# A vision-transformer layer on eight cores: gated tiles two slots later, the last pair's first products ahead of their gates, and work of the first pair moved from GpSimd to VectorE

## The edit

- There are three bias-tile buffers, not two.
- In the first pair, for every other unit (six of twelve), GpSimd makes only the near-key part of the bias tile, and VectorE adds the own-key part to the scores in PSUM, two additions of 98x98 per head.
- VectorE, not GpSimd, makes the low parts of the expert weights, one slot after ScalarE's high parts.
- The projection bias of the first two pairs is added to `h` at slot 21 instead of 10 and 16.
- First products of gated tiles start at slot 17 instead of 15 of the next pair, with the second products two slots later as well.
- In the last pair the first products run at slots 10 to 15, ahead of the gates: ScalarE empties them with a ReLU into `hid`, VectorE later multiplies `hid` by the gates from slot 15 on, two tiles to a slot, and both accumulators take two tiles to a slot.

```diff
-PROB_BUFS, PROBT_BUFS, TILE_BUFS = 4, 4, 2
+PROB_BUFS, PROBT_BUFS, TILE_BUFS = 4, 4, 3
...
-FC_AT = tuple(15 + i for i in range(RT))
-Y0_AT = (15, 15) + tuple(17 + i for i in range(RT))
-Y1_AT = (29, 29, 30, 31, 31, 32, 33, 33, 34, 35, 35, 36, 37, 37)
-Y1_LAST = Y0_AT
+FC_AT = tuple(17 + i for i in range(RT))
+Y0_AT = (17, 18) + tuple(19 + i for i in range(RT))
+Y1_AT = (31, 31, 32, 33, 33, 34, 35, 35, 36, 37, 37, 38, 39, 39)
+
+FC_LAST = (10, 10, 11, 11, 12, 12, 13, 13, 14, 14, 15, 15)
+GATED_LAST = tuple(15 + i // 2 for i in range(RT))
+Y_LAST = (15, 15) + tuple(17 + i // 2 for i in range(RT))
 FC_LOW_AT = tuple(9 + 2 * i for i in range(7))
...
+def own_by_vector(U):
+
+    return U < PAIR_HEADS // 2 and U % 2 == 0
+
+
+def sums_ahead(N):
+
+    return sum(4 if own_by_vector(n // 2) else 2 for n in range(N))
...
-        y1 = Y1_LAST if f == PAIRS - 1 else Y1_AT
+        last_pair = f == PAIRS - 1
+        y0, y1, fc = (Y_LAST, Y_LAST, FC_LAST) if last_pair else (Y0_AT, Y1_AT, FC_AT)
         for n, j in enumerate(y_order(f, 0)):
-            if base + Y0_AT[n] == h:
+            if base + y0[n] == h:
...
-            if base + FC_AT[i] == h:
+            if base + fc[i] == h:
                 tasks.append(("fc", f, i))
+            if last_pair and base + GATED_LAST[i] == h:
+                tasks.append(("gated", f, i))
...
-        if max(next_base + PB_LATER, 10) == h:
+        if max(next_base + PB_LATER, 21) == h:
...
     for n, at in enumerate(FC_LOW_AT):
         if at == h:
             tasks.append(("fc_w", n))
+        if at + 1 == h:
+            tasks.append(("fc_rest", n))
...
+        SQUARED = [task[1:] for at in range(FIRST, LAST) for task in planned(at)
+                   if task[0] == ("gated" if task[1:2] == (PAIRS - 1,) and task[2:3] < (RT,) else "fc")]
+        HID_NO = {key: n for n, key in enumerate(SQUARED)}
...
-            def fc_low(n):
-
-                cols = slice(n * 256, (n + 1) * 256)
-                pool.wait_ge(fc_high_ready, n + 1)
-                pool.tensor_tensor(w_fc[:, 1, 0, cols], fc_raw[:, 0, cols], plain(w_fc[:, 0, 0, cols]), ALU.subtract)
-                pool.tensor_tensor(w_fc[0:CHI, 1, 1, cols], fc_raw[0:CHI, 1, cols], plain(w_fc[0:CHI, 0, 1, cols]),
-                                   ALU.subtract).then_inc(fc_low_ready, 1)
...
-                for e in range(2):
+                for e in range(0 if own_by_vector(U) else 2):
...
+                if own_by_vector(U):
+                    last.then_inc(bias_ready, 1)
+                    return
                 last.then_inc(own_ready, 1)
-                pool.wait_ge(own_ready, U + 1)
+                pool.wait_ge(own_ready, U + 1 - sum(own_by_vector(n) for n in range(U)))
                 own_cols = bias_tile[:, buf].rearrange("q e i (b c) -> q e (i b) c", c=HALF)[:, :, 0::3, :]
                 pool.tensor_tensor(own_cols, own_cols, own_tile[:, buf], ALU.add).then_inc(bias_ready, 1)
...
-                    elif task[0] == "fc_w":
-                        fc_low(task[1])
...
+            def relu_ahead(f, i):
+
+                filled(act, "fc", f, i)
+                hid_unused(act, f - 1, i)
+                free(nc.scalar.activation(hid[:, i, :], psum("fc", f, i)[:, 0:PT], ACT.Relu), "fc", f, i)
...
                 tile = hid[0:rows, i, :]
-                emptied(act, "fc", f, i)
+                if f == PAIRS - 1 and i < RT:
+                    act.wait_ge(gated_ahead, i + 1)
+                else:
+                    emptied(act, "fc", f, i)
                 nc.scalar.activation(tile, tile, ACT.Square).then_inc(hid_ready, 1)
...
                     elif task[0] == "fc":
                         if task[2] >= RT:
                             shared_out(*task[1:])
+                        elif task[1] == PAIRS - 1:
+                            relu_ahead(*task[1:])
+                            continue
+                        squares.append(task[1:])
+                    elif task[0] == "gated":
                         squares.append(task[1:])
...
+            def fc_low(n):
+
+                cols = slice(n * 256, (n + 1) * 256)
+                dve.wait_ge(fc_high_ready, n + 1)
+                nc.vector.tensor_tensor(w_fc[:, 1, 0, cols], fc_raw[:, 0, cols], plain(w_fc[:, 0, 0, cols]), ALU.subtract)
+                nc.vector.tensor_tensor(w_fc[0:CHI, 1, 1, cols], fc_raw[0:CHI, 1, cols], plain(w_fc[0:CHI, 0, 1, cols]),
+                                   ALU.subtract).then_inc(fc_low_ready, 1)
...
+                done, sums = sums_ahead(N), 1
+                if own_by_vector(U):
+                    sums = 2
+                    for half in range(2):
+                        cols = sc[0:HALF, half * TOKENS + half * HALF:half * TOKENS + (half + 1) * HALF]
+                        dve.wait_ge(biased, done + half + 1)
+                        nc.vector.scalar_tensor_tensor(
+                            out=cols, in0=ident[0:HALF, 0:HALF], scalar=diff[:, pair % 2, 2 * img + half, n * NEAR:n * NEAR + 1],
+                            in1=cols, op0=ALU.mult, op1=ALU.add).then_inc(biased, 1)
...
                 for half in range(2):
                     cols = sc[0:HALF, half * TOKENS:(half + 1) * TOKENS]
-                    dve.wait_ge(biased, 2 * N + half + 1)
+                    dve.wait_ge(biased, done + 2 * sums - 1 + half)
                     last = nc.vector.tensor_tensor_reduce(
                         out=probs[:, N % PROB_BUFS, half, :], in0=cols, in1=bias_tile[:, U % TILE_BUFS, e, half, :], scale=-(HD ** -0.5), scalar=3.0e38,
                         op0=ALU.add, op1=ALU.min, accum_out=low[:, N % PROB_BUFS, half:half + 1])
...
+            def gated_ahead_tile(f, i):
+
+                emptied(dve, "fc", f, i)
+                dve.wait_ge(gate_in[i], 16 * (1 if i % 3 != 1 else 2) * (f + 1))
+                nc.vector.tensor_tensor(hid[:, i, :], hid[:, i, :], gate[:, i, :], ALU.mult).then_inc(gated_ahead, 1)
...
-                    elif task[0] == "fc" and task[2] < RT:
+                    elif task[0] == "fc_rest":
+                        fc_low(task[1])
+                    elif task[0] == "fc" and task[2] < RT and task[1] < PAIRS - 1:
                         gated_tile(*task[1:])
+                    elif task[0] == "gated":
+                        gated_ahead_tile(*task[1:])
```

More of the change, by code:

```diff
@@ L308, in vit_kernel @@
         gates_out_done, gate_in = sem("gates_out_done"), [sem(f"gate_in_{i}") for i in range(RT)]
-        hid_ready = sem("hid_ready")
+        gated_ahead, hid_ready = sem("gated_ahead"), sem("hid_ready")
         y_done, y_used = [sem("y_done_0"), sem("y_done_1")], sem("y_used")
@@ L370, in vit_kernel @@
         NORM_NO = {key: n for n, key in enumerate(NORMS)}
-        HID_NO = {task[1:]: n for n, task in enumerate(
-            task for at in range(FIRST, LAST) for task in planned(at) if task[0] == "fc")}
-        GATED_NO = {key: n for n, key in enumerate(key for key in HID_NO if key[1] < RT)}
+        SQUARED = [task[1:] for at in range(FIRST, LAST) for task in planned(at)
+                   if task[0] == ("gated" if task[1:2] == (PAIRS - 1,) and task[2:3] < (RT,) else "fc")]
+        HID_NO = {key: n for n, key in enumerate(SQUARED)}
         def hid_unused(engine, f, j):
```

## The computation

```python
h = patches(images) @ W.T + b                          # 196 tokens of 192 channels per image
x = layernorm(h)
q, k, v = heads(x @ qkv_w.T)                           # 12 heads of 16
bias = take_along_axis(einsum('bhid,dm->bhim', q, rpe_w), bucket)   # 4 distance buckets are used
h = h + softmax(q @ k.T + bias) @ v @ proj_w.T + proj_b
x = layernorm(h)
scores = sigmoid(x @ router_w.T)                       # 8 experts, the best 2 kept and normalised
shared = square(relu(x @ w_fc_sh)) @ w_proj_sh
routed = sum over experts e of combine[:, e] * (square(relu(x @ w1[e])) @ w2[e])
out = h + shared + routed
```

## Baseline

| | |
|---|---|
| time, median of 3 runs | 383.3 us (382.1 to 383.8) |
| profiled execution | 386.57 us, span 384.8 us on its slowest core, the others 372.9 to 383.6 us |
| busy, of the span | TensorE 318.1 us (83%), GpSimd 212.9 (55%), VectorE 209.3 (54%), ScalarE 198.8 (52%) |
| chain that ended last | TensorE 45%, GpSimd 18%, VectorE 14%, nothing shown 9%, ScalarE 8%, DMA 5% |
| wide-mask addition on VectorE (L744) | 192 of 0.359 us |
| gated tile on VectorE (L833) | 48 of 0.566 us |
| VectorE idle before the first gated tile of pairs 1, 2, 3, 4 | 6.03, 4.61, 5.30 and 8.92 us |

### Profiler output for the unedited kernel

The page is one execution under the profiler, slowest core; times in us unless marked ns, Lnnn a source line. Parts: engine busy times, 40 slices in busy tenths (PEclk is TensorE's granted clock), DMA queues, the critical chain, the costliest instruction groups (busy, mean ns, idle before and its releaser), DMA issues.

```text
span 384.8 us, 7683 instructions; the slowest of 8 cores (372.9 to 384.8 us)
## 1 busy us (share of the span) xinstructions
PE 318.1 (83%) x2474; PEld 274.2 (71%) x2474; DVE 209.3 (54%) x923; ACT 198.8 (52%) x649; POOL 212.9 (55%) x471
## 2 busy tenths in 40 slices
PE   5966968586979648999998599999984999774996
PEld 3955856375868448889776488897763889673996
DVE  1263586644686945656759465558584534441122
ACT  1024687576848454777485557773864562211121
POOL 4016999999997693373686954647866300110000
PEclk8979889789889996999999879999997899998899
DMA  6696111111000036000000480000006400004701
GB/s 200 193 301 218 33 34 34 31 33 32 3 1 2 2 50 194 11 2 0 3 3 0 51 226 10 2 1 3 3 1 126 160 2 0 2 1 90 191 3 31
DMA packets 13784, 21.94 MB, mean 57 GB/s; under 512 B 2408, under 2 KB 11056, under 8 KB 13488
## 3 DMA queue, kind: packets, MB, share of 16 engines
q1 hardware_dynamic: 13744, 21.45, 20.6%
HBM read 20.19 MB, written 1.25 MB: 56 GB/s over the span
## 4 chain that ended last, share of the span: by engine, by line
PE 45%; POOL 18%; DVE 14%; issue 9%; ACT 8%; DMA 5%; POOLq 0%; SPq 0%; DVEq 0%
PE bank L902 16%; PE bank L1059 12%; POOL bias_tile L485 5%; POOL own_tile L479 5%; PE bank L912 5%; ACT probs L571 4%; POOL bias_tile L490 4%; PE bank L974 3%; PE bank L961 2%; DMA gate<-gate_rows 2%; PE bank L992 2%; DVE probs L754 2%; PE bank L1016 2%; DMA x<-in_x 2%; DVE stats L698 2%
## 5 line engine op out<-in xcount | busy, mean ns | idle before, releaser
L571 ACT ACTIVATE probs<-probs,low 98x196 f32<-98x196 f32 x192 | 86.6, 454 | 65.1 <-DVE low L754 65.1
L1059 PE MATMUL bank<-w_out,hid 128*98 128x192 f32 x448 | 89.1, 337 | 12.0 <-ACT hid L619 11.5
L479 POOL TENSOR_SCALAR own_tile<-ident,diff 98x98 f32<-98x98 f32 x192 | 64.4, 354 | 56.0 <-DVE low L754 44.3
L1059 PEld LDWEIGHTS bank<-w_out,hid 128*98 128x98 f32 x448 | 70.5, 170 | 16.3 <-ACT hid L619 15.3
L902 PE MATMUL bank<-x2t,w_fc 128*128 128x392 f32 (+1 forms) x280 | 69.6, 381 | 10.1 <-DVE hid L833 8.8
L744 DVE SCALAR_TENSOR_TENSOR bank<-wide_masks,diff,bank 98x140 f32<-98x140 f32 x192 | 60.3, 359 | 21.9 <-PE bank L961 21.9
L833 DVE SCALAR_TENSOR_TENSOR hid<-bank,gate 128x392 f32<-128x392 f32 x48 | 27.2, 566 | 81.0 <-PE bank L902 55.5
L754 DVE CUSTOM_DVE_ANT_0 probs<-bank,bias_tile 98x196 f32<-98x196 f32 x192 | 61.2, 355 | 16.4 <-POOL bias_tile L490 15.8
L485 POOL TENSOR_SCALAR bias_tile<-near_masks,diff 98x112 f32<-98x112 f32 x192 | 65.2, 358 | 0.0
L974 PE MATMUL bank<-ident,probs 98*98 98x98 f32 x384 | 50.8, 260 | 14.4 <-ACT probs L571 14.4
L582 ACT COPY probs_t<-bank 98x392 f32<-98x392 f32 x96 | 46.1, 480 | 27.7 <-PE bank L974 26.9
(11 more groups left out here) (91 smaller groups left out, 317.0 us busy)
## 6 DMA issues: line engine op xcount, KB each, us to landing
gate<-gate_rows SPq DMA_DIRECT2D x32, 196.0 KB, 6.6
x<-in_x SPq DMA_DIRECT2D x16, 294.0 KB, 5.6
gate<-gate_rows SPq DMA_DIRECT2D x32, 98.0 KB, 6.3
gate<-in_w_fc SPq DMA_DIRECT2D x1, 1792.0 KB, 12.8
w_out<-in_w_out SPq DMA_DIRECT2D x1, 1344.0 KB
out<-h SPq DMA_DIRECT2D x8, 147.0 KB
hid<-in_w_qk SPq DMA_DIRECT2D x1, 640.0 KB, 4.8
w_tok<-in_w_tok SPq DMA_DIRECT2D x1, 576.0 KB, 5.2
```

The lines of the kernel that those rows point to most:

```text
L479: pool.tensor_scalar(own_tile[:, buf, e, half, :], ident[0:HALF, 0:HALF], diff[:, pair % 2, 2 * img + half, at:at + 1], 1.0, ALU.mult, ALU ...
L571: last = nc.scalar.activation(probs[:, N % PROB_BUFS, half, :], probs[:, N % PROB_BUFS, half, :], ACT.Exp, bias=low[:, N % PROB_BUFS, half ...
L1059: last = nc.tensor.matmul(psum("y", f, b)[0:HALF, (t % 2) * C:(t % 2 + 1) * C], hid[:, j, t * HALF:(t + 1) * HALF], w_out[:, j, :], start= ...
```

## Forecast, written ahead of the run

GpSimd was taken to set the pace in the first pair; gains of 9 there, 9 at three gate waits and 8 at the end sum to 26 us, less two for new waits, giving 359 us, range 350 to 370.

## Measured

New time over old: 0.969, so faster.

The changed kernel took 372.4 us (median of 4 runs, 369.6 to 381.7) against 383.6 us before; the ratio is 0.969 with a 95% interval of 0.962 to 0.975.

A forecast was written before the change was run, and what follows sets the result against it.

The forecast's parts named there:

- GpSimd sets the pace in the first pair: First pair, 32 to 110 us: GpSimd is busy 40.06 of 41 and 25.50 of 26 us; its 78 us fall to about 54.
- VectorE has room for 13 us: First pair: VectorE, busy 47 us of 78, takes 24 own-key additions and 14 subtractions and comes to about 60 us.
- the stage gains 9 us: First pair: with three engines near 60 us and work in order between them, some 69 us, a gain of 9.
- the strongest way to end slower: VectorE's 13 us fall onto each head's chain, late gates cost 3 us, nothing won in the middle: about 390 us; slower 0.05.
- the 0.35 us that it put on a subtraction: First pair: estimated time of each of the 14 weight low-part subtractions on VectorE, against 0.73 us each on GpSimd.
- TensorE stays near its 61 us of work there: First pair: TensorE was busy 61 us of 78, partly at a lower clock, and is counted among three engines near 60.
- Two slots of attention cover most of the three waits for gates: Next three stages: VectorE's waits of 6.03, 4.61 and 5.30 us at first gated tiles shrink, 3 us each, 9 in all.
- The tail gains 8 us: At the end: twelve first products, 10.7 us, move into the wait for gates; gate transposes come about 3 us later; 8 counted.
- The sum of 26 us: Whole kernel: gains of 9 in the first pair, 9 at the gates and 8 at the end, less two for new waits.

## Review

### Why the prediction was wrong

The direction was right and the size was not: 24 us were forecast, 11 to 12 came. Stages are told apart here by a copy that ScalarE makes once in every slot, and their times are medians over the cores of a profiled execution. The kernel became faster because TensorE stands idle less: on one core its idle time from the first scores to the end fell from 53.9 to 42.1 us. By stages this is the start of the first pair and its slots 24 to 40 (6.9 us, less 1.9 that slots 0 to 24 lost), the waits for gates (9.0 us, less 5.1 given back in the slots behind them) and the tail, from slot 94 to the end (3.1 us). Against forecasts of 9, 9 and 8 us that is 5.0, 3.9 and 3.1. Timed alone, the first pair's part had a ratio of 0.995 (0.990 to 1.000), the later gated tiles took 378.3 us against 385.3 (two runs, no interval), and the last pair's reordering had a ratio of 0.984 (0.978 to 0.990). **The main cause of the shortfall is that what was taken from one place came back on the path in another: VectorE's new work in the first pair cost as much there as GpSimd's relief gave (61.6 us for its 24 slots, 59.7 before, 52.1 to 54.3 with this work left out), and the products that were shifted to cover the waits made the slots behind them and the tail longer.**

- *GpSimd sets the pace in the first pair, and loses 24 us of work.* Right. Its busy time between 32 and 73 us fell from 40.06 to 27.91 us, and in slots 0 to 24 VectorE's wait for its bias tiles fell from 11.2 to 0.4 us. Over the whole kernel it lost 21.6 us.
- *VectorE has room for 13 us, and with three engines near 60 us of 78 the stage gains 9 us.* This step failed. A busy share of about 60% was taken for room, but each own-key addition stands between a head's scores and its exponential, and each subtraction ahead of the next head's. With them the first 24 slots took 61.6 us (59.7 before); with them left out, 52.1 to 54.3 us. So the relief of GpSimd was worth 5 to 8 us there, near the forecast, and VectorE's new work took back 7 to 9.5. The prediction had named this, as the strongest way to end slower. The term was also sized too small: no run shows the 0.35 us that it put on a subtraction, and the 14 took 0.62 and 0.41 us on average, 7.3 us together. What was left of this part is the earlier start (slot 0 at 35.7 instead of 38.7 us, which also has the loading of inputs in it) and slots 24 to 40 (40.7 instead of 44.6 us; with this part alone 41.0 to 41.6).
- *TensorE stays near its 61 us of work there.* It fell to a lower clock. In slots 8 to 16 the granted clock was 0.73, against 0.83 before and 0.89 with VectorE's new work left out. Between two cores of that latter execution the stretch of slots 8 to 14, with the same 99 matmuls, took 12.4 us at 0.86 and 15.9 us at 0.65. And 66 matmuls that nothing needs, six a slot and put ahead of the transposes, held the clock at 1.00 in slots 8 to 16 and made the 24 slots 2.6 us shorter. This agrees with the Trainium skill, page "TensorE: Matmul & The Clock Gate", section "What's actually happening": "the default state is throttled, and activity releases the throttle". On one core, of the 9.1 us that the slots 0 to 24 gained when VectorE's new work was left out, 5.1 us were idle time of TensorE and 4.0 us its busy time, which goes with the clock (0.84 and 0.90). With the unneeded matmuls in both kernels VectorE's work still costs 3.2 us, all of it in slots 14 to 24.
- *Two slots of attention cover most of the three waits for gates, 3 us each, as TensorE has little else to do in them.* The waits did shrink: the three stretches of slots that hold them became 2.2, 2.1 and 4.7 us shorter, 9.0 together, and TensorE's idle time in them fell from 10.4 to 3.8 us. What failed is that nothing was put down for the slots behind them. TensorE had been busy for 40.9 of 45.9 us in slots 48 to 64 and 39.8 of 42.9 us in slots 72 to 88, and these became 2.7 and 2.4 us longer, with 5 and 7 more recorded matmuls. The loss is in their first eight slots, where on core 0 ten more matmuls of first products are recorded and five fewer of second products: slots 48 to 56 took 23.6 us before, 25.6 us on the four cores with the same granted clock of 1.00, and 26.9 us on the four with 0.94. With the later tiles alone it was 11.8 us won and 6.1 given back.
- *The tail gains 8 us by taking twelve first products, 10.7 us, out of the time behind the gates, which come 3 us later.* The mechanism was right and the size was not: in the changed kernel twelve tiles' second products run in one block of 15.9 us. Alone, this gave 5.4 us in the tail and 6 us in the time, with the gates 3.9 us later. The products were counted at their cost and not at the idle time that they fill: of the 5.4 us, 4.5 are TensorE's idle time in the tail, which fell from 11.5 to 7.0. In the whole change the tail gave 3.1 us, since two first and two second products of pair 3, two slots later, now reach into it: from slot 94 to the end TensorE has 373 recorded matmuls on core 1, 355 before.
- *The sum of 26 us* added three terms as if they were separate, and took two off. In the middle and in the tail the same shift was counted as a gain in one place and not as work in the next.

What stays open: how the 7 to 9.5 us of VectorE's new work split between the own-key additions and the weight low parts, which were left out together; and what the third bias-tile buffer and the later projection bias do by themselves, which no run shows without the rest of the first pair's part.

### What to carry to other kernels

Before work is moved to an engine that is 60% busy, see where in its queue it lands: an operation in a serial chain (scores, bias, exponential, transpose) costs its full time there, and may cost more when the engine behind it then idles and its clock falls. When a stage is shifted by some slots to cover a wait, list what arrives in the slots behind it and at the end; on an engine that is some 90% busy there, as TensorE was here, it comes on top (5.1 us of the 9.0 won were lost again). Work that is put into a wait wins about the idle time that it fills (4.5 of the 5.4 us in the tail here), whatever it costs itself. Time the parts of such a change alone, and compare stage by stage with a marker that every kernel has (here one copy in each slot), because the gains and losses of single stages are larger than their sum.

### What the runs showed of the hardware

- Matmuls that nothing needs can make a stretch shorter: 84 more records of them in slots 8 to 16 of the first pair, 22.4 us on one core, made it 20.2 us, with a granted clock of 1.00 instead of 0.73. Where VectorE's new work was left out, and the clock over the 24 slots was 0.90, the same matmuls cost 3.3 us.
- Cores of one execution can differ by the granted clock alone: with the later gated tiles alone, the stretch of slots 64 to 72 with its 194 matmuls took 24.5 us at 1.00 and 27.2 us at 0.88, with about 1.06 us of idle time in both. A difference of 2 to 3 us in a single stage of one core is no evidence on a change.
- The subtraction that was 0.73 us on GpSimd for 128x256 elements, estimated at 0.35 us for VectorE, was recorded at 0.62 us on average there (five of the seven at 0.41 to 0.45, two above 1.07), and at 0.41 us for 64 partitions.
